# Rotation tile by tile, low parts of the weights on VectorE, and new instruction orders in a four-layer decoder kernel

### Which function is being tuned?

```python
# four layers (2 sequences of 256 tokens, 16 heads of 16):
h = rmsnorm(x, n1[l]); q, k, v = split(h @ Wqkv[l].T + bqkv[l], 3)
q = apply_rope(split_heads(q), cos, sin); k = apply_rope(split_heads(k), cos, sin)
x = x + merge_heads(sdpa(q, k, v, causal_bias)) @ Wo[l].T + bo[l]
h2 = rmsnorm(x, n2[l])
x = x + merge_heads(sdpa(h2 @ Wq_c[l].T, *kv(memory, Wkv_c[l]), cross_bias)) @ Wo_c[l].T
h3 = rmsnorm(x, n3[l])
x = x + silu(h3 @ Wg[l].T) * (h3 @ Wu[l].T) @ Wd[l].T      # hidden size 1024
# behind them: rmsnorm, x + sigmoid window attention, layernorm,
# x + bitlinear(silu(bitlinear(x, w_gate)) * bitlinear(x, w_up), w_down)
```

### What does the change do?

The rotation goes by token tile: `sines`, `cosines` and `add_sines` take a tile, and `rotated_T` transposes two head groups of one tile, so that a round of scores waits only for the tiles that it reads. `split_low` is issued by VectorE instead of GpSimd, with the same operation on the same shapes. The first and last layer have orders of their own, and the two middle layers run in a loop whose seam lies inside the self-attention: layer l issues the first scores, maxima and rotations of layer l+1 between its own last hidden blocks and its down projection. The load of block counts and the masks of cross-attention are formed later, in other buffers. Loads, products and shapes of all else stay.

```diff
+        rowF, rowI = On[1][0:1, :, :].rearrange("p t n -> p (t n)"), oT[1][0:1, :, :].rearrange("p k n -> p (k n)").bitcast(I32)
...
-            def rotated_T(l, b, s):
-                pe.wait_ge(qr_set[b], l + 1)
-                use = f"tq{b}{s}"
+            def rotated_T(l, b, t, m):
+                pe.wait_ge(qr_set[b], l * QT + t + 1)
+                use = f"tq{b}{t}{m}"
                 next_bank(l, use)
                 pe.wait_ge(*free_for(l, use))
-                for w in range(2):
-                    for t in range(QT):
-                        mm = pe.transpose(bank(l, use)[:, w * L + t * P:w * L + (t + 1) * P], block_of(b, t, w, s), ident)
+                for n in range(4):
+                    mm = pe.transpose(bank(l, use)[:, n * P:(n + 1) * P], block_of(b, t, n % 2, 2 * m + n // 2), ident)
...
-                    for s in ss:
-                        pe.wait_ge(*emptied(l, f"tq{b}{s}"))
+                    for m in sorted({s // 2 for s in ss}):
+                        for q in range(t + 1):
+                            pe.wait_ge(*emptied(l, f"tq{b}{q}{m}"))
...
# TensorE, middle layer, from the hidden blocks of the second sequence on
                 gate_up(l, 1, 2)
+                norm_T(l + 1, 0, 0)
                 gate_up(l, 1, 3)
                 gate_up(l, 1, 4)
+                queries_keys(l + 1, 0, 0)
+                queries_keys(l + 1, 0, 1)
                 gate_up(l, 1, 5)
                 gate_up(l, 1, 6)
+                rotated_T(l + 1, 0, 0, 1)
+                rotated_T(l + 1, 0, 0, 0)
                 gate_up(l, 1, 7)
+                scores(l + 1, 0)
+                rotated_T(l + 1, 0, 1, 0)
                 down(l, 1, range(0, 4))
+                scores(l + 1, 1)
+                maxima_T(l + 1, 0)
                 down(l, 1, range(4, FT))
+                scores_T(l + 1, 0)
+                rotated_T(l + 1, 0, 1, 1)
+                values(l + 1, 0)
+                maxima_T(l + 1, 1)
+                norm_T(l + 1, 0, 1)
...
# VectorE
-            def cosines(l, b):
-                for t in range(QT):
-                    dve.wait_ge(*emptied(l, f"qk{b}{t}"))
+            def cosines(l, b, t):
+                dve.wait_ge(*emptied(l, f"qk{b}{t}"))
...
+            def split_low(l, n):
+                f = n % FT
+                dve.wait_ge(wh_set, l * B * FT + n + 1)
+                dve.tensor_tensor(w_low(n), WCt[:, :, f * P:(f + 1) * P], w_high(n), ALU.subtract).then_inc(wl_set, 1)
...
# VectorE, middle layer, an excerpt of its new order
                 residual(l, 1, "cwo1")
                 hidden(l, 0, 5)
                 hidden(l, 0, 6)
+                split_low(l, 8)
                 mean_square(l, 2, 1)
+                split_low(l, 9)
                 normalise(l, 2, 1)
+                split_low(l, 10)
                 hidden(l, 0, 7)
                 weigh_T(l, 2, 1)
...
# GpSimd
-            def sines(l, b):
+            def sines(l, b, t):
...
-            def split_low(l, n):
-                f = n % FT
-                pool.wait_ge(wh_set, l * B * FT + n + 1)
-                nc.gpsimd.tensor_tensor(w_low(n), WCt[:, :, f * P:(f + 1) * P], w_high(n), ALU.subtract).then_inc(wl_set, 1)
...
# the start, TensorE
             norm_T(0, 0, 0)
             queries_keys(0, 0, 0)
             queries_keys(0, 0, 1)
-            rotated_T(0, 0, 2)
-            rotated_T(0, 0, 1)
-            rotated_T(0, 0, 3)
-            rotated_T(0, 0, 0)
             values(0, 0)
-            pe.wait_ge(consts_set, 2)
+            rotated_T(0, 0, 0, 0)
+            rotated_T(0, 0, 0, 1)
+            norm_T(0, 0, 1)
+            pe.wait_ge(consts_set, 1)
+            scores(0, 0)
```

More of the change, by code:

```diff
@@ new lines, in _ @@
+            rotated_T(0, 0, 1, 1)
+            scores_T(0, 0)
+            maxima_T(0, 1)
+            queries_keys(0, 1, 1)
+            scores(0, 2)
+            values(0, 1)
+            rotated_T(0, 1, 0, 1)
+            scores_T(0, 1)
+            maxima_T(0, 2)
+            pv(0, 0)
+            rotated_T(0, 1, 0, 0)
+            rotated_T(0, 1, 1, 1)
+            scores_T(0, 2)
+            outputs_T(0, 0)
+            pv(0, 1)
+            rotated_T(0, 1, 1, 0)
+            scores(0, 3)
@@ new lines, in _ @@
+            outputs_T(0, 1)
+            pv(0, 2)
+            outputs_T(0, 2)
+            scores(0, 4)
+            out_T(0, 0, "oT0", 2)
+            maxima_T(0, 3)
+            out_proj(0, 0, "wo0", Wo, "oT0")
+            scores_T(0, 3)
+            mask_by_key()
+            maxima_T(0, 4)
+            cross_kv(0, 0)
+            norm_T(0, 1, 0)
+            scores(0, 5)
+            cross_kT(0, 0)
+            cross_q(0, 0)
+            scores_T(0, 4)
+            cross_qT(0, 0, 0)
+            maxima_T(0, 5)
@@ new lines, in _ @@
+            pv(0, 3)
+            scores_T(0, 5)
+            outputs_T(0, 3)
+            pv(0, 4)
+            cross_qT(0, 0, 1)
+            scores(0, 6)
+            outputs_T(0, 4)
+            pv(0, 5)
+            outputs_T(0, 5)
+            scores(0, 7)
+            out_T(0, 1, "oT1", 5)
+            maxima_T(0, 6)
+            out_proj(0, 1, "wo1", Wo, "oT1")
+            scores_T(0, 6)
+            maxima_T(0, 7)
+            cross_kv(0, 1)
+            norm_T(0, 1, 1)
+            scores_T(0, 7)
@@ L1033, in _ @@
+            pv(0, 6)
+            cross_q(0, 1)
+            cross_kT(0, 1)
+            outputs_T(0, 6)
+            pv(0, 7)
+            cross_qT(0, 1, 0)
+            outputs_T(0, 7)
+            scores(0, 8)
+            cross_qT(0, 1, 1)
             pe.wait_ge(nb_set, 1)
             nb = pe.value_load(NB[0:1, 0:1], min_val=0, max_val=NBLK)
-            for l in range(NL - 1):
-                layer(l)
-            last_layer_and_window(NL - 1)
+            all_blocks(0, 0)
+            out_T(0, 0, "coT0", 7)
@@ new lines, in _ @@
+            scores(0, 9)
+            maxima_T(0, 8)
+            out_proj(0, 0, "cwo0", Woc, "coT0")
+            scores_T(0, 8)
+            maxima_T(0, 9)
+            norm_T(0, 2, 0)
+            pv(0, 8)
+            scores_T(0, 9)
+            gate_up(0, 0, 0)
+            outputs_T(0, 8)
+            pv(0, 9)
+            gate_up(0, 0, 1)
+            outputs_T(0, 9)
+            gate_up(0, 0, 2)
+            gate_up(0, 0, 3)
+            gate_up(0, 0, 4)
+            all_blocks(0, 1)
+            out_T(0, 1, "coT1", 9)
@@ new lines, in _ @@
+            gate_up(0, 0, 5)
+            gate_up(0, 0, 6)
+            out_proj(0, 1, "cwo1", Woc, "coT1")
+            gate_up(0, 0, 7)
+            down(0, 0, range(0, 4))
+            norm_T(0, 2, 1)
+            down(0, 0, range(4, FT))
+            gate_up(0, 1, 0)
+            gate_up(0, 1, 1)
+            gate_up(0, 1, 2)
+            norm_T(1, 0, 0)
+            gate_up(0, 1, 3)
+            gate_up(0, 1, 4)
+            queries_keys(1, 0, 0)
+            queries_keys(1, 0, 1)
+            gate_up(0, 1, 5)
@@ new lines, in _ @@
+            gate_up(0, 1, 6)
+            rotated_T(1, 0, 0, 1)
+            rotated_T(1, 0, 0, 0)
+            gate_up(0, 1, 7)
+            pe.wait_ge(consts_set, 1)
+            scores(1, 0)
+            rotated_T(1, 0, 1, 0)
+            down(0, 1, range(0, 4))
+            scores(1, 1)
+            maxima_T(1, 0)
+            down(0, 1, range(4, FT))
+            scores_T(1, 0)
+            rotated_T(1, 0, 1, 1)
+            values(1, 0)
+            maxima_T(1, 1)
+            norm_T(1, 0, 1)
@@ new lines, in _ @@
+            scores(1, 2)
+            queries_keys(1, 1, 0)
+            pv(1, 0)
+            scores_T(1, 1)
+            maxima_T(1, 2)
+            queries_keys(1, 1, 1)
+            rotated_T(1, 1, 0, 0)
+            scores_T(1, 2)
+            rotated_T(1, 1, 0, 1)
+            for l in range(1, NL - 1):
+                layer(l)
+            values(NL - 1, 1)
+            outputs_T(NL - 1, 0)
+            scores(NL - 1, 3)
+            pv(NL - 1, 1)
+            rotated_T(NL - 1, 1, 1, 0)
@@ new lines, in _ @@
+            rotated_T(NL - 1, 1, 1, 1)
+            outputs_T(NL - 1, 1)
+            scores(NL - 1, 4)
+            pv(NL - 1, 2)
+            outputs_T(NL - 1, 2)
+            maxima_T(NL - 1, 3)
+            out_T(NL - 1, 0, "oT0", 2)
+            scores_T(NL - 1, 3)
+            maxima_T(NL - 1, 4)
+            out_proj(NL - 1, 0, "wo0", Wo, "oT0")
+            scores(NL - 1, 5)
+            cross_kv(NL - 1, 0)
+            pv(NL - 1, 3)
+            scores_T(NL - 1, 4)
+            norm_T(NL - 1, 1, 0)
@@ new lines, in _ @@
+            maxima_T(NL - 1, 5)
+            cross_kT(NL - 1, 0)
+            cross_q(NL - 1, 0)
+            scores_T(NL - 1, 5)
+            cross_qT(NL - 1, 0, 0)
+            outputs_T(NL - 1, 3)
+            pv(NL - 1, 4)
+            cross_qT(NL - 1, 0, 1)
+            scores(NL - 1, 6)
+            outputs_T(NL - 1, 4)
+            pv(NL - 1, 5)
+            cross_kv(NL - 1, 1)
+            outputs_T(NL - 1, 5)
```

(335 more changed lines are left out.)

1111 lines of the change are left out of this document (471 added, 640 removed).

### Where does the old version spend its time?

One profiled execution on the slowest core, in us unless ns is written; L12 is line 12 of the kernel. 1 busy time (PEld: TensorE's weight loads), 2 busy tenths in 40 slices (PEclk: granted clock), 3 DMA queues, 4 the chain that ended last, 5 costly groups with the idle time before them and its releaser, 6 DMA issues.

```text
span 683.7 us, 13672 instructions
## 1 busy us (share of the span) xinstructions
PE 579.7 (85%) x5806; PEld 431.9 (63%) x5806; DVE 331.2 (48%) x584; ACT 281.7 (41%) x498; POOL 192.5 (28%) x172
## 2 busy tenths in 40 slices
PE   3589788989889897899888898999788988999855
PEld 1456655677756664687666655878466556897624
DVE  5463542445463443346455334534743433454587
ACT  1134333633234442632253444523256437344732
POOL 3331210245231311245142111642313002664100
PEclk9899899999999999999999999999999999999988
DMA  8600010010400010010410010102200100000000
GB/s 345 268 5 28 2 62 4 2 64 1 185 12 22 2 62 3 3 63 0 185 33 1 2 64 2 65 0 100 87 2 1 64 2 2 3 1 1 2 0 32
DMA packets 4548, 30.50 MB, mean 45 GB/s; under 512 B 1137, under 2 KB 1649, under 8 KB 2674
## 3 DMA queue, kind: packets, MB, share of 16 engines
q1 hardware_dynamic: 4466, 29.35, 11.4%
HBM read 28.82 MB, written 0.52 MB: 43 GB/s over the span
## 4 chain that ended last, share of the span: by engine, by line
PE 58%; DVE 21%; issue 10%; ACT 6%; POOL 4%; DMA 1%; POOLq 0%; DVEq 0%
PE psD L324 14%; PE QD L617 6%; DVE AQ L1557 6%; PE QD L404 5%; PE psD L630 5%; DVE hs L1502 4%; PE QD L439 3%; PE psD L318 3%; DVE AQ L1554 3%; PE QD L390 3%; PE psD L459 2%; POOL HID L2103 2%; PE QD L432 2%; DVE AQ L1545 2%; PE psD L357 2%
## 5 line engine op out<-in xcount | busy, mean ns | idle before, releaser
L2125 POOL TENSOR_TENSOR WFL<-WC,WFH 128x512 fp32r<-128x512 f32 x64 | 81.9, 1293 | 167.1 <-ACT WFH L1173 166.7
L1128 ACT ACTIVATE PTR<-QD 128x2048 f32<-128x2048 f32 x40 | 75.1, 1877 | 43.0 <-PE QD L439 23.3
L324 PE MATMUL psD<-WAB,hT 128*128 128x256 f32 (+1 forms) x216 | 68.9, 460 | 2.2 <-DVE hT L1511 2.2
L617 PE MATMUL QD<-HH,WFH 128*128 128x256 f32 x224 | 67.4, 301 | 0.3
L1557 DVE TENSOR_REDUCE AQ<-QD 128x8 f32<-128x2048 f32 (+1 forms) x24 | 54.9, 2287 | 25.3 <-PE QD L404 25.3
L617 PE MATMUL QD<-HH,WFL 128*128 128x256 f32 x224 | 63.2, 282 | 0.0
L617 PE MATMUL QD<-HL,WFH 128*128 128x256 f32 x224 | 63.2, 282 | 0.0
L1554 DVE TENSOR_REDUCE AQ<-QD 128x16 f32<-128x2048 f32 x16 | 36.7, 2293 | 54.1 <-PE QD L404 54.1
L2119 POOL TENSOR_SCALAR_AFFINE_SELECT PTR<-PTR 128x1024 f32<-128x1024 f32 (+1 forms) x24 | 33.6, 1399 | 103.1 <-ACT PTR L1128 103.1
L1124 ACT ACTIVATE QO<-psD 128x512 f32<-128x512 f32 (+1 forms) x40 | 20.5, 512 | 93.3 <-PE psD L417 93.3
L630 PE MATMUL psD<-WC,HID 128*128 128x256 f32 x256 | 56.9, 379 | 0.0
(11 more groups left out here) (167 smaller groups left out, 1041.7 us busy)
## 6 DMA issues: line engine op xcount, KB each, us to landing
WC<-in_wc SPq DMA_DIRECT2D x4, 3072.0 KB, 11.3
WAB<-in_wa SPq DMA_DIRECT2D x4, 1024.0 KB, 4.9
WAB<-in_wb SPq DMA_DIRECT2D x4, 1024.0 KB, 4.9
WF<-in_wf SPq DMA_DIRECT2D x1, 3072.0 KB, 22.6
bias<-in_bias SPq DMA_DIRECT2D x4, 512.0 KB, 3.9
WAB<-in_wt SPq DMA_DIRECT2D x1, 1024.0 KB, 4.8
X<-in_x SPq DMA_DIRECT2D x1, 512.0 KB, 3.5
out_x<-X SPq DMA_DIRECT2D x4, 128.0 KB, 1.7
```

Of the source, the lines that this page charges most:

```text
L324: mm = pe.matmul(bank(l, use)[:, col:col + n], lhs(k), rhs(k), start=(k == 0), stop=(k == KT - 1))
L617: mm = pe.matmul(S[:, w * L:(w + 1) * L], wp[:, m, :], hp[:, k, :], start=(k == 0 and j == 0), stop=(k == KT - 1 and j == 2))
L1128: nc.scalar.activation(PTR[:, r % 2, :], QD[:, :], ACT.Exp, scale=SCALE).then_inc(t_exp, 1)
L2125: nc.gpsimd.tensor_tensor(w_low(n), WCt[:, :, f * P:(f + 1) * P], w_high(n), ALU.subtract).then_inc(wl_set, 1)
```

### How long did it take before?

| what | before |
|---|---|
| time, median of 3 | 687.65 us (686.07 to 689.31) |
| the profiled execution: time, span | 685.54 us, 683.7 us |
| TensorE matmul busy | 579.7 us (85%) |
| VectorE busy | 331.2 us (48%) |
| ScalarE busy | 281.7 us (41%) |
| GpSimd busy | 192.5 us (28%) |
| mean granted clock of TensorE | 0.968 of full speed |
| layer 1, the 150.0 us from 182 to 332: TensorE busy, VectorE busy | 132.0 us, 68.9 us |

### What did the forecast say?

The prediction took TensorE to set the pace, with only its idle time to be won. From 687.65 us it took off 21 us of waits and idle time and added 1 us for VectorE's subtractions: about 668 us, range 653 to 682.

### What happened to the run time?

Faster: a run takes 6.7% less time than it did.

| | before | after |
|---|---|---|
| time, median of 4 | 686.86 us | 641.57 us (639.23 to 641.86) |
| ratio, after to before | | 0.933 (0.929 to 0.936) |
| the profiled execution: time, span | 685.54, 683.7 us | 641.86, 639.7 us |
| TensorE busy, and idle in the span | 579.7, 104.0 us | 574.2, 65.5 us |
| VectorE busy | 331.2 us | 351.2 us |

The change saves 45.3 us. In the two spans it is 44.0 us: 38.5 us of TensorE's idle time and 5.5 us of its busy time.

The account below looks back on a forecast made before the run.

Parts of the forecast that it names:

- the price of the new orders: Seams, last layer and tail: 5 us from waits behind the maxima and 3 us for new orders of last layer and tail.
- TensorE sets the pace, only its idle time is to be won.: Layer 1: TensorE busy for 132.0 of 150.0 us, so some 18 us idle per such layer to win; no product removed.
- The waits behind the maxima fall by 5 us, since scores overlap the down projection.: TensorE's waits behind maxima, 8.7 and 7.3 us, fall by about 5 as next-layer scores overlap the down projection.
- Half of the waits for the rotation goes, 6 us.: TensorE's waits for the rotation, 11.3 us, 5.7 of them at the start: rotating by halves takes away 6 us.
- The waits for normalised rows behind the start fall by 7 us.: TensorE's 11.0 us behind the start falls by about 7, as GpSimd's subtraction no longer slows VectorE.
- 3 us for the last layer and the tail, a guess.: New orders of last layer and tail: 3 us, guessed from 18.4 us of idle time in the last 67.
- 1 us for the subtractions ahead of something urgent.: VectorE gets 64 subtractions, 44.3 us, mostly beside hidden blocks; 1 us in all charged for those delaying something urgent.
- the three listed kinds: TensorE's waits the forecast listed: normalised rows 20.9 us, rotation 11.3 us, behind the maxima 8.7 and 7.3 us.
- The rival: In-order VectorE's subtractions delay urgent work by 11 us, early scores hold PSUM banks at seams: 693 us; slower, chance 0.09.

### Why was the prediction wrong?

The direction was right, and 641.57 us lies below the range of 653 to 682 us: I forecast a gain of 20 us, and it was 45.3 us. The main cause of the measured gain is the new orders of the instructions. With the tiles and the low parts changed but the old orders kept, the kernel took 675.18 us; the orders took it to 641.57 us, 33.6 us of the 45.3.

**The step that failed** is the price of the new orders. The sum held two terms for them: 5 us from the waits behind the maxima, because scores of the next layer overlap the down projection, and 3 us for the last layer and the tail. That is 8 us against 33.6 us measured. The other two parts, the rotation by tiles and the low parts on VectorE, were priced at 12 us together, and together, in the old order, they gave 12.2 us. How I had divided these 12 us was luck: I took 6 us for each, and alone they gave 7.0 and 2.6 us.

- "TensorE sets the pace, only its idle time is to be won." Held in the main: its idle time fell from 104.0 to 65.5 us. But 5.5 us came from its busy time, which I had taken as fixed. In the kernel before, behind a wait of 1.64 us for maxima at a seam, the granted clock was 0.50 in the next 3.0 us of scores, and 1.00 in the same scores after the change. At two seams this was worth 2.6 us; the cause of the rest stays open. The Trainium skill says in "TensorE: Matmul & The Clock Gate" (What's actually happening): "the default state is throttled, and activity releases the throttle". These runs agree with it: 0.50 was seen behind waits, and 1.00 in busy stretches.
- "The waits behind the maxima fall by 5 us, since scores overlap the down projection." They fell by 12.0 us, from 16.0 to 4.0. The mechanism that I named was right and near its price: at the three seams TensorE had waited 6.3 us for maxima, and half a down projection, 3.6 us of TensorE work, covers VectorE's 2.29 us wholly. What I had not looked for stood elsewhere: one wait of 4.2 us in layer 0, in which VectorE formed the masks of cross-attention ahead of the maxima, and three of 0.8 us behind a later round.
- With the first rounds of scores and their maxima put back behind the down projection, the changed kernel took 659.44 us, 17.9 us more. That shows how much the new order hangs on its overlap, not that the overlap earned 17.9 us: TensorE stood idle for 4.7 us at the first seam of that run, against 2.1 us for maxima at the same seam of the kernel before. No run took a single piece of the new orders into the old ones, so how the 33.6 us divide among the pieces stays open.
- "Half of the waits for the rotation goes, 6 us." All 11.3 us went. The tiles alone, in the old order, left 3.4 us of it and gained 7.0 us of time, 4.2 of them at the start; that the rest went too is the order's doing. At the start other waits stand in its place: 3.0 us for normalised rows, and 2.8 instead of 2.1 us for maxima.
- "The waits for normalised rows behind the start fall by 7 us." They fell by 4.1 us, from 11.0 to 6.9. The reason given was right: the 2.65 us of the late normalisations became 0.61 us. What it is worth depends on the order. With the low parts moved to VectorE alone the kernel took 684.15 us, a gain of 2.6 us, and TensorE waited 2.4 us for hidden products; with them moved back in the changed kernel it took 655.97 us, a loss of 14.4 us. With GpSimd merely busy in the same way beside the changed kernel it took 659.78 us, so GpSimd need not form the low parts for the loss to be there. One wait of 4.2 us in that run came half from work that stood behind the extra work in GpSimd's queue and half from slower VectorE instructions; how the whole loss divides between these two was not separated.
- "3 us for the last layer and the tail, a guess." The tail gave 5.4 us, and the last layer by itself cost 2.9 us, together 2.5 us.
- "1 us for the subtractions ahead of something urgent." Nothing in the changed kernel contradicts it: TensorE waits for the hidden products for less than 1 us there, although the subtraction takes 737 ns and not 692. With low parts placed by hand in the old order such waits were 5.7 us, so the small price too is the order's.
- Left out of the sum: waits that I didn't list. Of the 38.5 us of idle time that went, the three listed kinds are 27.4 us and all others 11.1 us. TensorE's wait for ScalarE's strips ahead of the scores of cross-attention, for one, fell from 5.0 to 0.7 us.
- The rival, VectorE's subtractions delaying what TensorE waits for, was not seen in the changed kernel.

The error was one of method: I took each wait by itself and cut it by a share that no row gave, and gave the new orders a price only where I saw a reason. The engine is worth 2.6 us in the old order and 14.4 us in the new one. The likely reason is that in the old order the next wait takes the place of one that is removed; only one such case was seen, the 2.4 us for hidden products.

### What carries over to other kernels?

For a wait of the pacing engine, ask the timeline for two lengths: what the other engine needs, and how much independent work could stand in between. If the work is longer, count the whole wait as gone, and look at the clock behind it too. Take a sum of waits apart by where they stand before giving it one reason: of 16.0 us behind the maxima only 6.3 us stood where the overlap could reach. And undoing a piece of a new order doesn't bring the old one back, so its loss is no measure of what the piece gained. Price a freed engine in the order that it will run in: in an order with other waits right behind, the same relief showed 2.6 instead of 14.4 us. And before giving GpSimd an elementwise job because it is idle, look at what VectorE reads and writes at that time.

### What did the runs show of the hardware?

GpSimd's elementwise work on SBUF, the on-chip memory of the activations, holds up VectorE instructions that have all operands there, and leaves alone those that read an operand from PSUM. With GpSimd busy beside the changed kernel, VectorE's normalisation took 580 instead of 348 ns and its subtraction of low parts 904 instead of 737 ns, while the product with an operand in PSUM took 425 instead of 428 ns. In the kernel before, late in layer 0, two normalisations take 2.65 us from 144.56 us on. GpSimd's timeline there:

```profile
144.48 3.85 POOL L2125 TENSOR_TENSOR WFL<-WC,WFH 128x512 fp32r<-128x512 f32 x3
```

Three subtractions of GpSimd run from 144.48 for 3.85 us, 1.28 us each, and each of the two normalisations takes about as long as one of them, 1.3 instead of 0.35 us. After the change the same is still to be seen where GpSimd adds a bias: the VectorE subtraction beside it takes 1.19 us.

```profile
285.85 1.29 POOL L2461 TENSOR_TENSOR X<-X,bias 128x512 f32<-128x512 f32 x1 [0.88 <-DVE hs L1704]
```

```profile
286.51 1.19 DVE L1860 TENSOR_TENSOR WFL<-WC,WFH 128x512 fp32r<-128x512 f32 x1
```

The Trainium skill, "SBUF — State Buffer" (SBUF: two separate sides), tells of a pair of ports that the two engines share as an exclusive lock, held for a whole instruction, and which VectorE needs for two operands in SBUF or in its two-port modes. The traces agree, down to the PSUM reader that keeps its 425 ns; that the normalisation, with one tensor as input, runs in a two-port mode is not shown here. GpSimd may pay as well: its subtraction of constants took 1435 ns beside VectorE's, against 1293 ns for the low parts in the kernel before, but the operands are not the same.
